# A recurrent linear-attention stack gated by experts: attention weights as one minus an exponential, keys kept as saturating integers, split products for "up" and for half b's norms, a feature-major opening, new hand-written orders

## The chip, the cores and the metric

One Trainium2 chip, all 8 cores. The kernel is launched once on every core with the same program and its own tokens; the cores do not talk to each other. The metric is the device time of the slowest core in microseconds (us).

## What is computed

Two sequences of 1024 tokens with 128 features. Each token is normalised (`xn`), then two branches use it:

```python
for i in range(8):                       # attention stack, 16 heads of 64 = 1024 features
    Q  = elu(x @ Wq[i] + bq[i]) + 1
    Kf = elu(x @ Wk[i] + bk[i]) + 1
    V  = x @ Wv[i] + bv[i]
    KV, sumK = sum_s(Kf * V), sum_s(Kf)          # over all 1024 tokens of the sequence
    att = Q * KV / (Q * sumK + 1e-6)
    x  = layer_norm(gelu(att @ Wo[i] + bo[i]) + x) * ln1_s + ln1_b
    h  = gelu(x @ W1[i] + b1[i])                 # 128 -> 512
    x  = layer_norm(gelu(h @ W2[i] + b2[i]) + x) * ln2_s + ln2_b
g = silu(experts(xn))                    # 32 experts of 64, the 4 best of the 4 best groups, and a shared one
out = x_in + x * g
```

`KV` and `sumK` are sums over a whole sequence, so nothing of `att` can be finished before every token's key of that layer is done.

## The kernel before

Four cores share a sequence. Each keeps the state of all 1024 tokens feature-major (128 features on partitions, tokens along the free dimension) and computes seven layers for all of them; in the last layer the queries and all that follows them are done only for its own 256 tokens. The tokens are cut into half a and half b of 512. The 1024 attention features are 8 blocks (j = 0 to 7) of 128. A unit is one block of one half: a tile of 128x512.

For each unit of q, k and v TensorE forms three products into one PSUM bank (L647 to L649): weights and state are split into an upper fp32r part and a remainder. `out`, `up`, `down` and the products with `centre` and `average` in the norms take fp32 operands as they are (L668, L694, L701, L680, L686); the trace shows each fp32 product as two instructions. There are 8 banks, and `BANK_STEPS` (L458) says which step fills which.

- Keys: `exp_k` (ScalarE, L769); for six of the eight blocks `clamp_k` (VectorE, min with 1, L935) and `phi_k` (L943, max with x+1, summed into `part_k`); for blocks 2 and 4 `relu_k` (ScalarE, L775) and `phi_k` (L951). `kv` (L959) multiplies by v and sums into `part_kv`.
- Queries: `exp_q` (ScalarE, L782), `curve_q` (VectorE, L965: min with 1, times 2^24, written as an integer), `phi_q` (L971: max with x+1), `lnphi` (ScalarE Ln, L787).
- When all keys of four blocks are there: `sums` (L978, L981), `lnc` (L794), `half` (L986). With these Q/(Q+c) is written as (1 + tanh((ln Q + ln c)/2))/2: `tanh` (ScalarE, L800). The constant part goes into a bias: `mean` (L992 to L999), `scale_wo` (VectorE, L1011, multiplies Wo), `wsum` (GpSimd, L857, three halvings), `const` (TensorE, L674), `bias_y` (L1017).
- Then for each half: `out` (L668), `gelu_y` (ScalarE, L815), `sum1` (L1055), `centre1`, `square1` (L829), `var1`, `ln_var1` (L834), `rstd1` (L839), `norm1` (L1071), `mid` (L1077), `up`, `hidden` (L820), `down`, `gelu_down` (L824), `sum2` (L1060), and the second norm in the same way, then `state_hi`, `state_lo` (L1083, L1087), on which the next layer's projections wait.
- The experts run beside it: three of 16 pairs and the shared one per layer from layer 1 on (`pair_up`, `pair_tanh`, `pair_sigmoid`, `pair_silu`, `pair_product`), and their weights are spread over partitions by a product with a selection matrix (`pair_spread`, L726, then `pair_weigh`, L1041).
- The next layer's weights: `upper_k`, `upper_v`, `upper_q`, `split_q` on VectorE (L1095 to L1104), `split_k`, `split_v` on GpSimd (L849).

What sets the order: each engine runs a list written out by hand (`PE_ORDER`, `ACT_ORDER`, `DVE_ORDER`, `POOL_ORDER`, L383 to L452), once per layer, with another for the last layer. `k:3_b` is block 3 of half b; a trailing `-` means that the step belongs to the layer before. Engines meet only by semaphores, so a step that waits holds all that stand behind it on its engine. ScalarE loads a table set (L756) whenever the next function is not in the loaded one; Exp and Ln share one set (`EXP_LN`), Gelu and Tanh another (`GELU`):

```python
if kind in ("exp_k", "exp_q", "lnphi", "lnc", "ln_var1", "rstd1", "ln_var2", "rstd2"):
    use(EXP_LN)
elif kind in ("tanh", "gelu_y", "hidden", "gelu_down", "pair_tanh", "gate_tanh"):
    use(GELU)
```

By these lists the sets change 14 times in each of layers 1 to 6. Before the layers an opening (L129 to L300, a block of its own) loads the tokens token-major, forms the norm on VectorE, transposes the result on TensorE and splits the first weights. At the end the own part of the state is gated, transposed back on TensorE (L1112, L747) and added to the input (L1115). SyncE issues all loads of the layers; ScalarE issues the first ones.

## Time and profile before

| | us |
|---|---|
| three runs: median (lowest, highest) | 648.99 (647.73, 667.5) |
| the profiled execution's own time | 646.81 |
| its span (core 3 of 8; the cores lie between 640.3 and 645.0) | 645.0 |
| busy in the span: PE, ACT, DVE, POOL | 583.5, 573.5, 492.9, 69.1 |

All rows below come from the one profiled execution, core 3, whose span is 1.8 us shorter than its own time. Durations of successive operations on one engine overlap a little in the records: the start of the next is what an operation really costs its engine.

### The profile page before, as it was taken

What the parts mean: (1) busy time and instruction counts of PE and PEld (TensorE: products, weight loads), DVE (VectorE), ACT (ScalarE), POOL (GpSimd) and SP (SyncE); (2) the same over time, 40 slices, a digit from 0 to 9 for tenths busy, and PEclk for the clock granted to TensorE, in tenths of its full rate; (3) what the DMA queues carried; (4) which work ended last, traced back from release to release, by engine and by line L of the source; (5) the groups of instructions that cost most, each with busy time, mean ns of one, the idle gap of its engine ahead of it and who ended that gap; (6) DMA issues with size and microseconds to landing.
All of it is one profiled execution on the core that took longest, in us unless ns stands there. A gap on an engine that the chain in (4) does not pass through costs nothing. (4 is left out here: it accounts for less than half of the span.)

```text
span 645.0 us, 7340 instructions; the slowest of 8 cores (640.3 to 645.0 us)
## 1 busy us (share of the span) xinstructions
PE 583.5 (90%) x1896; PEld 351.7 (55%) x1896; DVE 492.9 (76%) x1284; ACT 573.5 (89%) x853; POOL 69.1 (11%) x72
## 2 busy tenths in 40 slices
PE   0598899989999899998999989999899998998875
PEld 0476434765457644675446754467544675435664
DVE  6699875997669966699567995689945899467942
ACT  3489889999899998999989999899998999989655
POOL 5100120001200012000130001300013000130010
PEclk9999999999999999998999999999999998999989
DMA  6520102001120011200012000220003100111000
GB/s 187 163 95 0 33 18 96 17 1 33 51 67 15 1 33 49 82 2 1 33 49 83 2 0 34 60 72 2 17 16 85 47 2 1 42 62 33 1 1 8
DMA packets 14089, 25.64 MB, mean 40 GB/s; under 512 B 2112, under 2 KB 3552, under 8 KB 13792
## 3 DMA queue, kind: packets, MB, share of 16 engines
q1 hardware_dynamic: 12752, 23.21, 11.7%
q10 hardware_dynamic: 1296, 1.97, 1.1%
q8 instruction: 15, 0.25, 0.2%
q14 instruction: 26, 0.21, 0.1%
HBM read 25.04 MB, written 0.13 MB: 39 GB/s over the span
## 5 line engine op out<-in xcount | busy, mean ns | idle before, releaser
L756 ACT ACT_TABLE_LOAD x106 | 136.0, 1283 | 2.7 <-PEq L124 0.9
L668 PE MATMUL bank<-query,wo_scaled 128*128 128x512 f32 (+1 forms) x240 | 108.1, 590 | 4.5 <-DVE part_kv L959 2.2
L769 ACT ACTIVATE phi_k<-bank,table_f 128x512 f32<-128x512 f32 x128 | 85.2, 691 | 7.9 <-PE bank L649 5.2
L959 DVE CUSTOM_DVE_ANT_0 phi_k<-phi_k,bank 128x512 f32<-128x512 f32 x128 | 85.4, 682 | 0.0
L971 DVE SCALAR_TENSOR_TENSOR query<-bank,bias_q,query 128x512 f32<-128x512 f32 (+1 forms) x120 | 85.1, 727 | 0.1
L782 ACT ACTIVATE query<-bank,table_f 128x512 f32<-128x512 f32 (+1 forms) x120 | 79.1, 679 | 3.2 <-PE bank L649 2.1
L800 ACT ACTIVATE query<-query,half_ln_c 128x512 f32<-128x512 f32 (+1 forms) x120 | 75.0, 696 | 1.8 <-DVE half_ln_c L986 1.7
L787 ACT ACTIVATE query<-query 128x512 f32<-128x512 f32 (+1 forms) x120 | 71.6, 620 | 2.7 <-DVE query L971 2.6
L668 PEld LDWEIGHTS bank<-query,wo_scaled 128*128 128x128 f32 x240 | 45.8, 195 | 49.4 <-issue 36.7
L943 DVE SCALAR_TENSOR_TENSOR phi_k<-bank,bias_k,phi_k 128x512 f32<-128x512 f32 x96 | 71.0, 745 | 0.9
L647 PE MATMUL bank<-state_h,wq_h 128*128 128x512 f32 (+1 forms) x120 | 51.9, 433 | 17.6 <-DVE phi_k L943 17.1
L647 PE MATMUL bank<-state_h,wk_h 128*128 128x512 f32 x128 | 56.2, 439 | 8.5 <-PEq L124 5.7
L647 PE MATMUL bank<-state_h,wv_h 128*128 128x512 f32 x128 | 60.9, 476 | 1.6 <-DVE part_kv L959 0.7
L694 PE MATMUL bank<-mid,up 128*128 128x512 f32 (+1 forms) x120 | 56.0, 580 | 3.0 <-issue 2.2
L701 PE MATMUL bank<-hidden,ff 128*128 128x512 f32 (+1 forms) x120 | 56.8, 587 | 0.0
L857 POOL TENSOR_TENSOR wo_scaled_sum<-wo_scaled 128x512 f32<-128x512 f32 x8 | 10.9, 1360 | 411.0 <-DVE wo_scaled L1011 411.0
L649 PE MATMUL bank<-state_l,wv_h 128*128 128x512 f32 x128 | 53.1, 414 | 0.0
L648 PE MATMUL bank<-state_h,wv_l 128*128 128x512 f32 x128 | 52.8, 413 | 0.0
L649 PE MATMUL bank<-state_l,wk_h 128*128 128x512 f32 x128 | 51.1, 399 | 0.0
L648 PE MATMUL bank<-state_h,wk_l 128*128 128x512 f32 x128 | 50.9, 398 | 0.0
L965 DVE TENSOR_SCALAR query<-query 128x512 int32<-128x512 f32 (+1 forms) x120 | 48.2, 411 | 3.0 <-ACT query L782 3.0
L935 DVE TENSOR_SCALAR phi_k<-phi_k 128x512 f32<-128x512 f32 x96 | 39.8, 421 | 12.3 <-ACT phi_k L769 12.3
(165 smaller groups left out, 972.8 us busy)
## 6 DMA issues: line engine op xcount, KB each, us to landing
wo<-in_wo SPq DMA_DIRECT2D x16, 256.0 KB, 2.6
raw_k<-in_wqkv SPq DMA_DIRECT2D x14, 256.0 KB, 2.7
raw_v<-in_wqkv SPq DMA_DIRECT2D x14, 256.0 KB, 3.0
raw_q<-in_wqkv SPq DMA_DIRECT2D x14, 256.0 KB, 3.7
w<-in_w SPq DMA_DIRECT2D x1, 2176.0 KB, 17.2
ff<-in_ff SPq DMA_DIRECT2D x8, 256.0 KB, 2.7
up<-in_ff SPq DMA_DIRECT2D x7, 256.0 KB, 2.6
w<-in_w SPq DMA_DIRECT2D x1, 1088.0 KB, 5.7
```

The lines of the kernel that those rows point to most:

```text
L647: pe.matmul(o, w_h[m][g][:, cols], state_h[:, at], start=True, stop=False)
L648: pe.matmul(o, w_l[m][g][:, cols], state_h[:, at], start=False, stop=False)
L649: pe.matmul(o, w_h[m][g][:, cols], state_l[:, at], start=False, stop=True).then_inc(ready, 1)
L668: pe.matmul(bank_of(kind, 0, h)[:, 0:n], wg[:, b, :], query[u % RING_Q][:, 0:n], start=(b == 0), stop=(b == CB - 1)).then_inc(out_done[h], 1)
L756: sc.preload_act_table_set(name)
L769: sc.activation(phi_k[u % RING_K][:, :], bank_of("k", b, h)[:, :], ACT.Exp, bias=table_f[:, layer, 1, b:b + 1]).then_inc(exp_k_done, 1)
L782: sc.activation(query[u % RING_Q][:, 0:n], bank_of("q", b, h)[:, 0:n], ACT.Exp, scale=1.0 / Q_STEPS, bias=table_f[:, layer, 0, b:b + 1]).t ...
L787: sc.activation(query[u % RING_Q][:, 0:n], query[u % RING_Q][:, 0:n], ACT.Ln, bias=Q_FLOOR)\
L800: sc.activation(query[u % RING_Q][:, 0:n], query[u % RING_Q][:, 0:n], ACT.Tanh, scale=0.5, bias=half_c[:, b:b + 1]).then_inc(tanh_done, 1)
L943: v.scalar_tensor_tensor(out=place[:, :], in0=bank_of("k", b, h)[:, :], scalar=bias_k1[:, layer, b:b + 1], in1=place[:, :], op0=ALU.add, o ...
L959: v.tensor_tensor_reduce(place[:, :], place[:, :], bank_of("v", b, h)[:, :], 1.0, 0.0, ALU.mult, ALU.add, part_kv[:, h, b:b + 1]).then_inc ...
L971: v.scalar_tensor_tensor(out=place, in0=bank_of("q", b, h)[:, 0:n], scalar=bias_q1[:, layer, b:b + 1], in1=place.bitcast(I32), op0=ALU.add ...
```

## The change

The attention weight is written another way: with phi = Q and c = sumK/1e-6, c phi/(1 + c phi) = 1 - exp(-ln(1 + c phi)). So `lnphi` and `tanh` become `ln_q` (Ln with scale c read from a [128,1] tile, bias 1) and `inv_q` (Exp of minus that); both are in the table set `EXP_LN`. `lnc` and `half` go, `sums` makes `slope`. `ln_q` needs `slope`, where `lnphi` needed nothing of the sums. The sign goes into `minus_mean` and `bias_y`.

Keys are scaled by 2^31 and the exponential is written as an integer that saturates, so `clamp_k` and `relu_k` go: `phi_k` is one operation for all blocks. For this the raw key and query weights are scaled on GpSimd (`scale_k`, `scale_q`), `upper_q` becomes a copy and `split_q` goes to GpSimd.

`up` becomes three products of split operands (`upper_up` on VectorE, `split_up` on GpSimd, `mid_hi` and `mid_lo` in place of `mid`). The norms of half b take two products of split operands (`upper1`, `lower1`, `sq_upper1`, `sq_lower1` and the same with 2, all on VectorE). The opening loads the tokens feature-major and does its norm with `centre` and `average` on TensorE, in the same block as the layers. `pair_spread` goes: the expert weights are written to device memory and read back, spread, by DMA. `pair_up` and `hidden`, `down` of half b run into the next layer. The result is formed and stored feature-major. All lists are new, with one of their own for layer 0. By them the sets change 6 times in each of layers 0 to 6 and 9 times in the last. The core of it:

```diff
-                    elif kind == "lnphi":
-                        sc.wait_ge(phi_q_done, u + 1)
-                        sc.activation(query..., query..., ACT.Ln, bias=Q_FLOOR)
-                    elif kind == "tanh":
-                        sc.wait_ge(half_done, 2 * layer + b // 4 + 1)
-                        sc.activation(query..., query..., ACT.Tanh, scale=0.5, bias=half_c[:, b:b + 1])
+                elif kind == "ln_q":
+                    sc.wait_ge(slope_done, 2 * layer + b // 4 + 1)
+                    sc.wait_ge(phi_q_done, u + 1)
+                    sc.activation(query..., query..., ACT.Ln, bias=1.0, scale=slope[:, b:b + 1])
+                elif kind == "inv_q":
+                    sc.wait_ge(ln_q_done, u + 1)
+                    sc.activation(query..., query..., ACT.Exp, scale=-1.0)
...
-                        v.tensor_scalar(phi_k..., phi_k..., 1.0, None, ALU.min)            # clamp_k
+                    sc.activation(phi_k[u % RING_K][:, :].bitcast(I32), bank_of("k", b, h)[:, :], ACT.Exp,
+                                  scale=1.0 / K_STEPS, bias=bias_ke[:, layer, b:b + 1])
+                    v.scalar_tensor_tensor(out=place[:, :], in0=bank_of("k", b, h)[:, :],
+                                           scalar=bias_k1[:, layer, b:b + 1], in1=place[:, :].bitcast(I32),
+                                           op0=ALU.add, op1=ALU.max, accum_out=part_k[:, h, b:b + 1])
...
+                elif kind in ("scale_k", "scale_q"):                                       # GpSimd
+                    pool.wait_ge(raw_in[m][b], 16 * (layer + 2))
+                    pool.tensor_scalar(raw[m][b][:, :], raw[m][b][:, :], steps_, 1.0, ALU.mult, ALU.mult)
...
+                elif kind in ("upper_k", "upper_q", "upper_v"):                            # VectorE
+                    v.wait_ge(raw_scaled[m][b], layer + 1)                                 # (k and q)
+                    v.tensor_copy(w_h[m][b][:, :], raw[m][b][:, :])
...
-                        pe.matmul(bank_of(kind, b, h)..., up[:, cols], mid[:, at], start=True, stop=True)
+                    pe.matmul(o, up_h[:, cols], part_h[:, at], start=True, stop=False)
+                    pe.matmul(o, up_l[:, cols], part_h[:, at], start=False, stop=False)
+                    pe.matmul(o, up_h[:, cols], part_l[:, at], start=False, stop=True)
...
+        SPLIT_SUMS, SPLIT_SQUARES = [(0, 1), (1, 1)], [(0, 1), (1, 1)]
+                        pe.matmul(o, centre[:, :], part_h[:, at], start=True, stop=False)
+                        pe.matmul(o, centre[:, :], part_l[:, at], start=False, stop=True)
...
+                elif kind == "scale_gate":
+                    v.scalar_tensor_tensor(out=scaled..., in0=bank_of("centre2", None, 0)..., in1=gate..., ...)
+                elif kind == "finish":
+                    v.tensor_tensor(scaled[:, :], scaled[:, :], y[:, 0:OWN], ALU.mult)
+                    v.tensor_tensor(result[:, :], scaled[:, :], base[:, :], ALU.add)
```

The new lists of layers 1 to 6 (PE, ACT, DVE, POOL):

```diff
+        PE
+            up:2_b- up:3_b- centre2_a- down:0_b- var2_a- down:1_b- down:2_b- down:3_b- pair_up:0 turn_weights- k:0_a
+            k:1_a v:0_a q:0_a centre2_b- q:1_a k:2_a k:3_a k:4_a var2_b- q:2_a v:1_a q:3_a k:5_a v:2_a q:4_a k:6_a
+            k:7_a v:3_a k:0_b v:4_a v:5_a k:1_b k:2_b v:6_a q:5_a k:3_b v:7_a k:4_b q:6_a v:0_b k:5_b k:6_b v:1_b
+            k:7_b q:7_a v:2_b q:0_b v:3_b v:4_b q:1_b v:5_b v:6_b v:7_b q:2_b out:0_a out:1_a q:3_b q:4_b q:5_b q:6_b
+            out:2_a q:7_b out:0_b out:3_a out:1_b out:4_a out:5_a const out:6_a out:2_b out:3_b out:7_a out:4_b
+            out:5_b out:6_b out:7_b centre1_a pair_up:1 var1_a centre1_b pair_up:2 var1_b up:0_a up:1_a up:2_a up:3_a
+            down:0_a down:1_a down:2_a down:3_a up:0_b up:1_b
+
+        ACT
+            hidden:1_b- hidden:2_b- hidden:3_b- square2_a- ln_var2_a- rstd2_a- gelu_down_b- pair_tanh:0 exp_k:0_a
+            exp_k:1_a exp_q:0_a square2_b- exp_q:1_a exp_k:2_a exp_k:3_a ln_var2_b- rstd2_b- exp_q:2_a exp_k:4_a
+            exp_k:5_a exp_k:6_a exp_q:3_a exp_q:4_a exp_k:7_a exp_k:0_b exp_k:1_b exp_k:2_b exp_q:5_a exp_k:3_b
+            exp_k:4_b exp_q:6_a ln_q:0_a ln_q:1_a exp_k:5_b exp_k:6_b ln_q:2_a inv_q:0_a exp_k:7_b ln_q:3_a exp_q:7_a
+            inv_q:1_a inv_q:2_a exp_q:0_b inv_q:3_a ln_q:4_a exp_q:1_b ln_q:5_a ln_q:6_a inv_q:4_a exp_q:2_b
+            inv_q:5_a inv_q:6_a ln_q:7_a ln_q:0_b exp_q:3_b inv_q:7_a inv_q:0_b exp_q:4_b ln_q:1_b exp_q:5_b
+            inv_q:1_b exp_q:6_b ln_q:2_b exp_q:7_b ln_q:3_b inv_q:2_b inv_q:3_b ln_q:4_b ln_q:5_b inv_q:4_b ln_q:6_b
+            inv_q:5_b inv_q:6_b ln_q:7_b inv_q:7_b gelu_y_a gelu_y_b square1_a ln_var1_a square1_b rstd1_a ln_var1_b
+            rstd1_b hidden:0_a pair_tanh:1 hidden:1_a hidden:2_a hidden:3_a gelu_down_a pair_tanh:2 hidden:0_b
+
+        DVE
+            route:3- route:4- route:5- pair_silu:2- pair_product:2- route:6- route:7- route:8- norm2_a- state_hi_a-
+            state_lo_a- sum2_b- weight_columns- pair_sigmoid:0 upper2_b- pair_silu:0 lower2_b- pair_product:0
+            phi_k:0_a phi_k:1_a kv:0_a sq_upper2_b- cut_q:0_a sq_lower2_b- cut_q:1_a phi_q:0_a phi_q:1_a phi_k:2_a
+            phi_k:3_a norm2_b- kv:1_a phi_k:4_a kv:2_a state_hi_b- cut_q:2_a state_lo_b- phi_k:5_a phi_k:6_a
+            cut_q:3_a kv:3_a phi_k:7_a kv:4_a phi_q:2_a phi_k:0_b kv:5_a kv:6_a phi_k:1_b phi_q:3_a phi_k:2_b
+            phi_k:3_b cut_q:4_a sums:0 kv:7_a kv:0_b phi_k:4_b phi_q:4_a cut_q:5_a phi_k:5_b kv:1_b phi_q:5_a
+            phi_k:6_b cut_q:6_a phi_k:7_b kv:2_b kv:3_b sums:1 mean:0 phi_q:6_a kv:4_b scale_wo:0 cut_q:0_b cut_q:7_a
+            phi_q:7_a phi_q:0_b kv:5_b cut_q:1_b kv:6_b kv:7_b cut_q:2_b phi_q:1_b phi_q:2_b cut_q:3_b mean:1
+            scale_wo:1 cut_q:4_b phi_q:3_b cut_q:5_b cut_q:6_b phi_q:4_b phi_q:5_b bias_y pair_weigh:0 phi_q:6_b
+            cut_q:7_b phi_q:7_b sum1_a upper_up sum1_b upper1_b lower1_b upper_v:0 upper_q:0 sq_upper1_b norm1_a
+            sq_lower1_b mid_hi_a mid_lo_a norm1_b pair_weigh:1 route:0 upper_q:1 upper_k:0 route:1 pair_sigmoid:1
+            mid_hi_b route:2 pair_weigh:2 mid_lo_b upper_v:1 pair_silu:1 pair_product:1 pair_sigmoid:2 sum2_a
+            upper_k:1
+
+        POOL
+            split_v:1- split_q:0- split_k:0- split_q:1- split_k:1- split_v:0- wsum split_up scale_k:0 scale_k:1
+            scale_q:1 scale_q:0
+
```

The opening in the new list of VectorE, and SyncE's loads in the order in which it issues them:

```diff
+            centre tables split_first:3 split_first:2 upper_up split_first:0 first_norm_a first_hi_a first_lo_a ...
+   SyncE: tokens a, raw_k1, tokens b, raw_v0, raw_v1, gw, gb, wo0, wo1, up, ff2   (ScalarE: raw_k0, tables, raw_q0, raw_q1)
```

## Rows read from the trace of the kernel before

**Rows 1.** Windows of one layer: busy time of each engine, in two parts.
```profile
core 3: us, PE busy (x) PEld busy (x) DVE busy (x) ACT busy (x) POOL busy (x), PEclk, DMA share, GB/s
184.00:231.40 47.40, 44.77 (x166) 31.13 (x165) 45.27 (x130) 46.66 (x74) 0.00 (x0) 0.96 0.06 17
231.40:263.80 32.40, 32.40 (x82) 14.33 (x80) 17.20 (x32) 28.99 (x39) 8.04 (x7) 1.00 0.19 58
```
**Rows 2.** Timeline of VectorE: start, duration; half a's state and the sums.
```profile
183.28 0.74 DVE L1087 SCALAR_TENSOR_TENSOR state_l<-state,table_g,state_h 128x512 fp32r<-128x512 f32 x1
...
224.72 0.16 DVE L978 TENSOR_TENSOR sum_k<-part_k 128x4 f32<-128x4 f32 x1
...
263.02 0.74 DVE L1087 SCALAR_TENSOR_TENSOR state_l<-state,table_g,state_h 128x512 fp32r<-128x512 f32 x1
...
580.18 0.74 DVE L1087 SCALAR_TENSOR_TENSOR state_l<-state,table_g,state_h 128x512 fp32r<-128x512 f32 x1
```
**Rows 3.** Timeline of ScalarE after the sums, in the same layer.
```profile
227.46 4.40 ACT L800 ACTIVATE query<-query,half_ln_c 128x512 f32<-128x512 f32 x7
...
233.17 1.67 ACT L787 ACTIVATE query<-query 128x512 f32<-128x512 f32 x3
...
237.34 0.69 ACT L815 ACTIVATE y<-bank,bias_y 128x512 f32<-128x512 f32 x1 [0.72 <-PE bank L668]
...
246.97 0.69 ACT L820 ACTIVATE hidden<-bank,table_g 128x512 f32<-128x512 f32 x1
...
255.51 0.69 ACT L824 ACTIVATE y<-bank,table_g 128x512 f32<-128x512 f32 x1 [0.47 <-PE bank L701]
...
258.21 0.60 ACT L829 ACTIVATE y<-bank 128x512 f32<-128x512 f32 x1 [0.29 <-PE bank L680]
```
**Rows 4.** Groups by line and form: count, busy us, mean ns, idle before.
```profile
L756 ACT ACT_TABLE_LOAD x106 | 136.0, 1283 | 2.7 <-PEq L124 0.9
...
L971 DVE SCALAR_TENSOR_TENSOR query<-bank,bias_q,query 128x512 f32<-128x512 f32 x112 | 81.2, 745 | 0.0
...
L935 DVE TENSOR_SCALAR phi_k<-phi_k 128x512 f32<-128x512 f32 x96 | 39.8, 421 | 12.3 <-ACT phi_k L769 12.3
...
L775 ACT ACTIVATE relu_k<-bank,table_f 128x512 f32<-128x512 f32 x32 | 22.0, 688 | 2.8 <-PE bank L649 2.6
```
**Rows 5.** Timeline of TensorE's weight loads: fp32 (L668), then fp32r (L649, L647).
```profile
240.33 0.19 PEld L668 LDWEIGHTS bank<-query,wo_scaled 128*128 128x128 f32 x1 [0.24 <-issue]
...
240.75 0.19 PEld L668 LDWEIGHTS bank<-query,wo_scaled 128*128 128x128 f32 x1 [0.24 <-issue]
...
195.36 0.19 PEld L647 LDWEIGHTS bank<-state_h,wv_h 128*128 128x128 f32 x1
195.59 0.19 PEld L648 LDWEIGHTS bank<-state_h,wv_l 128*128 128x128 f32 x1
```
**Rows 6.** Timeline of GpSimd and VectorE where both run, and a one-input GpSimd operation.
```profile
248.12 1.26 POOL L849 TENSOR_TENSOR wv_l<-raw_v,wv_h 128x512 fp32r<-128x512 f32 x1 [13.88 <-DVE wv_h L1095]
248.29 1.64 DVE L1104 SCALAR_TENSOR_TENSOR wq_l<-raw_q,wq_h 128x512 fp32r<-128x512 f32 x1
...
239.19 0.69 DVE L1104 SCALAR_TENSOR_TENSOR wq_l<-raw_q,wq_h 128x512 fp32r<-128x512 f32 x1
...
4.09 2.15 POOL L276 TENSOR_SCALAR_AFFINE_SELECT select<-select 32x2048 f32<-32x2048 f32 x1
```
**Rows 7.** Timeline of the opening: tokens in, query weights in, first projection.
```profile
5.44 0.69 DVE L182 TENSOR_REDUCE mean<-x 128x4 f32<-128x512 f32 x1 [5.44 <-DMA x<-in_x]
...
22.50 0.43 DVE L207 TENSOR_SCALAR wq_h<-raw_q 128x512 fp32r<-128x512 f32 x1 [1.44 <-DMA raw_q<-in_wqkv]
...
26.10 0.77 PE L647 MATMUL bank<-state_h,wk_h 128*128 128x512 f32 x1 [5.66 <-PEq L124]
```
**Rows 8.** Timeline of VectorE at the end: the last norm and the result.
```profile
638.61 0.48 DVE L1071 SCALAR_TENSOR_TENSOR state<-bank,table_g,y 128x256 f32<-128x256 f32 x1 [3.50 <-ACT y L839]
...
642.33 0.42 DVE L1115 TENSOR_TENSOR result<-x_own,bank 128x256 f32<-128x256 f32 x1 [0.53 <-PE bank L747]
```

1819 lines of the change are left out of this document (936 added, 883 removed), and 16 rows, old and new, of the table BANK_STEPS.

## The prediction

> **What bounds the kernel now.** I first read the page's shares: TensorE and ScalarE are both near nine tenths busy, so neither alone tells what ends a layer. Next the timeline of VectorE, for the moment at which half a's split state is ready (`state_lo_a`, end of L1087), on which the next layer's projections wait. It comes at 184.0 us for layer 1, 263.8 for layer 2 and 580.9 for layer 6 [rows 2]; the five layers between take (580.18 - 183.28)/5 = 79.4 us each. Then the windows of one layer, cut where the projections end [rows 1]: in the first 47.4 us ScalarE is busy 46.7 and VectorE 45.3; in the last 32.4 us TensorE never stops, ScalarE is busy 29.0 and VectorE 17.2. So the first part is held by VectorE and ScalarE together, the second by TensorE and a long chain (out, norm, up, down, norm) in which each step waits for the last.
>
> Layer 2 cuts into three stages, which I use below:
> - A, from `state_lo_a` (184.0) to the second `sums` (224.7): 40.7 us [rows 2].
> - B, from there to the end of `gelu_y_a` (237.34 + 0.69 = 238.0): 13.3 us [rows 2, 3].
> - C, from there to the next `state_lo_a` (263.8): 25.7 us [rows 2, 3].
> Together 79.7.
>
> **The change, part by part.**
>
> *Work on ScalarE.* The lists load tables 106 times before and 51 times after: 55 x 1.283 = 71 us less; 32 `relu_k` at 0.688 are 22 us less [rows 4]. Ln and Exp take the place of Ln and Tanh one for one. This is 93 us of an engine, not of the time: about two thirds of it lies where something else ends the stage.
>
> *Stage A* becomes VectorE's alone. I counted the steps of both lists between the same two marks. Before: 12 `clamp_k`, 16 `phi_k`, 13 `curve_q`, 13 `phi_q`, 12 `kv`. After: 16, 7, 6 and 12 of the last four, no clamps; `upper2_b`, `lower2_b`, `sq_upper2_b`, `sq_lower2_b` are new. One-input SBUF operations last 0.421 us and those with a PSUM operand 0.745 [rows 4], and the next starts some 0.08 earlier, so 0.34 and 0.67. Gone: 18 x 0.34 + 7 x 0.67 = 10.8. Added: two copies and two subtractions, 2 x 0.34 + 2 x 0.61 (0.69 less 0.08 [rows 6]) = 1.9. A = 40.7 - 8.9 = 31.8 us. The 6 cuts and 7 `phi_q` are not saved but put off to B, under ScalarE's work. TensorE must give 16 k, 12 v and 8 q here at 3 x 0.23 = 0.70 us [rows 5]: 25 us, hidden. ScalarE has some 20 us, hidden.
>
> *Stage B* grows. Ln now needs the slope, so no `ln_q` of blocks 4 to 7 of a, nor any of b, can start before the sums. By the list 12 `ln_q`, 12 `inv_q` and 7 `exp_q` stand between the slope and `gelu_y_a`, where before there were 12 operations (7 tanh, 3 Ln, two small ones) and three loads. Seven tanh with a pointer bias took 4.40 us, 0.63 each; three Ln without a pointer 1.67, 0.56 each [rows 3]. I price `ln_q` and `exp_q`, which read pointers, at 0.63 and `inv_q` at 0.56: 19 x 0.63 + 12 x 0.56 = 18.7. With a table load of 1.28, `gelu_y_a` 0.69 and 0.1 for the slope, B = 20.8 us, 7.5 more than before. Both ends: all at 0.56 gives 19.4; 0.2 lost in each of 12 handovers from Ln to Exp of one tile gives 23.2. VectorE has 9 cuts, 10 `phi_q`, 4 `kv` and the small sums (about 15 us), TensorE 16 `out` at 2 x 0.43 = 0.86 (13.7 [rows 5]) and the last v and q (7): both fit, TensorE just.
>
> The ScalarE: Activation LUTs page of the Trainium skill (What ACT_TABLE_LOAD costs) has each [128,1] pointer operand add 93 ns to an ACTIVATE; the trace agrees roughly, with 0.07 between the two kinds [rows 3]. By its figure B would be 19 x 0.02 = 0.4 us longer.
>
> *Stage C* loses two loads in its middle. Before, `hidden:0_a` starts at 246.97 (8.9 after `gelu_y_a`), `gelu_down_a` at 255.51: 8.5 us in which stand four `hidden`, b's `ln_var1`, `rstd1` and a load on each side [rows 3]. After, b's norm comes before `hidden:0_a`: b's chain (sum, two halves, centre, square, two halves, average, Ln, Exp, load) has twelve steps and about 9.0 us, so the start stays. Then four `hidden` paced by `up` at 0.70, one `pair_tanh` and a last `down` of 0.86: 4.2 us in place of 8.5. From the end of `gelu_down_a` to `square2_a` it was 2.0 us (256.20 to 258.21 [rows 3]); now `pair_tanh` and four `hidden` of b stand between, 3.4 us. `mid_lo` adds nothing more, since b's chain is the later one. C = 25.7 - 4.3 + 1.4 = 22.8.
>
> *TensorE* per layer: eight `up` 0.86 to 0.70, four norm products of b 0.86 to 0.47, three spreads gone at 0.43: 4.1 us less. It needed about 73 and needs about 69, below the 75 to 76 that A, B and C give, so this only fits B and C together. It costs nothing and gives little.
>
> *GpSimd* goes from 7 to 14 operations a layer: four `scale`, two `split_q`, one `split_up` more. `upper_q:0` on VectorE waits for `scale_q:0`, the last of five behind `upper_up`, and behind it stand `sq_upper1_b` and `norm1_a`. A two-input operation takes 1.26; the one-input one on 2048 elements takes 2.15 [rows 6], a quarter of which is 0.54. Scaling costs between 0.54 and 1.26 a piece; I take 0.8, nearer the one-input row. Then `scale_q:0` ends 2.6 + 3.2 = 5.8 us into C, where `sq_upper1_b` could start at 4.5: 1.0 us after what the norm of b has to spare. With 0.54 it is nothing, with 1.26 it is 2.8. C = 23.8.
>
> Sum for a layer: 31.8 + 20.8 + 23.8 = 76.4 in place of 79.7: 3.3 us, 20 us over six layers.
>
> *Opening.* Tokens were there at 5.4 us, the first projection began at 26.1 [rows 7]. After: centre, square, average, Ln, Exp, product, two halves for a, about 9 us by the same rows with TensorE slow at first. But `first_norm_a` stands behind `upper_up`, which waits for `up`, the tenth load of 256 KB. The last query weights came at 22.5 [rows 7] with the 2.2 MB of expert weights in front; those now go last. I take 15 for `up` and 17 for the first projection (ends: 14.5, the chain alone, and 22, nothing gained by the order): 9 us. Layer 0 is a layer like the others, with `gelu_y_a` ahead of seven of b's Exp and Ln but one more pair of loads, and b's norm of the opening inside: 5 us.
>
> *Last layer and end.* Twelve clamps gone, four split steps added: 2 us. From the last `norm2` to the result's end it was 642.75 - 638.61 = 4.1 us [rows 8] (load, tanh, gate, product, transpose, sum); now two 256-wide operations of 0.42: 3.2 less. `mid_lo` costs 0.5. Together 5 us. The output DMA stays.
>
> Sum: 9 + 5 + 20 + 5 = 39 us; 646.8 - 39.3 = 607.5, say 607 us. The profiled execution is 2 us under the median shown, within its spread.
>
> **Rivals.**
> 1. *The order packs better than my serial chain.* For it: before, TensorE was full in C and ScalarE 98% in A [rows 1], and both are relieved. If a layer comes down to TensorE's 69 with 3 us of waits, 72.2: six more times 4.2, 582 us.
> 2. *The slope wait eats the gain.* B is 23.2 and the scaling costs 2.8: a layer is 31.8 + 23.2 + 25.6 = 80.6; with 14 and 5 gained at the ends and 5 lost in the middle, 633 us. Against it: in the Ln and tanh runs ScalarE has no gaps [rows 3].
> 3. *GpSimd blocks VectorE; slower.* Next to a GpSimd subtraction the same VectorE operation took 1.64 instead of 0.69 [rows 6]. Seven more GpSimd operations are up to 7 x 1.26 = 8.8 us a layer. If all of it lands on VectorE where it is the bound, a layer takes 85: 607 + 7 x 8.8 = 668 us. From 5.6 us a layer on the gain is gone, from 7.5 on it is measurably slower. Against: `phi_k`, `kv` and `phi_q` read one operand from PSUM, and most GpSimd work lies in C, where VectorE is half idle [rows 1]. The SBUF — State Buffer page of the Trainium skill (Who interferes with whom) says that the two share a port pair under an exclusive lock, which 2-port copies and operations with two SBUF inputs need; the 1.64 agrees, and by this rule the cuts and `lower` steps are held, the `phi` steps not.
> 4. *It does not do what it says*: the spread expert weights come back late from memory and hold SyncE's next loads, or `upper_up` holds VectorE past 22 us, and the middle gives nothing: 640 us. Against: the spreads of a layer are loaded one layer ahead of their use.
>
> **Chances.** Forecast 607 (own range 594 to 622): 0.56. Rival 1: 0.18. Rival 2: 0.18, of which 0.05 over 636. Rival 3: 0.05, of which 0.03 over 662. Rival 4: 0.03. A measurement of this kernel tells about 2% from no change: 636 and 662. Faster: 0.56 + 0.18 + 0.13 = 0.87; within: 0.05 + 0.02 + 0.03 = 0.10; slower: 0.03. The range for 8 in 10 leaves out the lower tail of rival 1 and the upper half of rival 2: 582 to 632.
>
> **What would show it.** Right: `state_lo_a` 76 us apart; VectorE full in A and ScalarE without gaps in B; 51 table loads; `gelu_y_a` some 21 us behind the sums, not 13; first projection near 17. Wrong: GpSimd scaling near 1.3 us or `sq_upper1_b` waiting on `upper_q`; cuts of over 0.6 us beside GpSimd (rival 3); Ln after Exp with gaps (rival 2); periods near 72 (rival 1).

## The result and the profile after

The ratio of the two kernels' times is 0.9715 [0.970, 0.973]: with 647.9 us before, that is 629.4 us after, 18.5 us less, where 607 (41 less) had been forecast. The direction was right, the size was not: 629.4 lies above the forecast's own range (594 to 622), and near rival 2's 633.

In seven of after's ten executions, the profiled one among them (its cores 2, 3, 6 and 7), some cores had a granted clock near 0.93 or less and were some 8 us or more longer, so the ratios here are of executions without this and I read core 4 of every kernel (before 640.3 us, after 624.0).

The stages are cut as in the prediction; all times below are of core 4 and from the timelines of VectorE (`state_lo_a`, second `sums`) and ScalarE (`gelu_y_a`). Each entry of A, B and C is the mean of six layers, in us; C in the fourth column is that of the four middle ones, one by one.

| kernel | A | B | C | C, four middle layers | first `state_lo_a` | after the last one | span |
|---|---|---|---|---|---|---|---|
| before | 40.7 | 12.9 | 25.7 | 25.7 25.7 25.7 25.7 | 101.7 | 63.2 | 640.3 |
| forecast | 31.8 | 20.8 | 23.8 | | | | |
| after | 30.4 | 20.6 | 27.2 | 26.9 27.1 25.7 27.1 | 96.1 | 58.8 | 624.0 |

A and B came out near the forecast, A 1.4 us shorter still. C did not: it grew by 1.5 instead of shrinking by 1.9. Its mean of six, 27.2, also holds layers 1 and 6, which are longer than the four middle ones (28.4 and 28.3). The windows of one layer, in the columns of [rows 1], here cut at A, B and C:

```profile
core 4: us, PE busy (x) PEld busy (x) DVE busy (x) ACT busy (x) POOL busy (x), PEclk, DMA share, GB/s
176.70:207.00 30.30, 29.48 (x120) 22.02 (x121) 30.27 (x83) 22.37 (x36) 0.00 (x0) 1.00 0.34 101
207.00:227.60 20.60, 20.60 (x64) 11.37 (x62) 16.18 (x43) 20.49 (x35) 2.70 (x3) 1.00 0.02 7
227.60:254.50 26.90, 22.50 (x65) 12.58 (x64) 17.92 (x32) 18.31 (x26) 12.37 (x11) 0.94 0.29 87
```

In A VectorE is busy 30.27 of 30.30 us. In B ScalarE is, 20.49 of 20.60. In C no engine is full (TensorE 22.5 of 26.9), and it is the one stage with a granted clock below 1: what holds it is a chain of waits. Its landmarks on ScalarE stand in the timeline below, which answers to [rows 3]: `gelu_y_a`, the Ln of b's norm, the first `hidden`, `gelu_down_a`, `square2_a`.

```profile
226.90 0.69 ACT L719 ACTIVATE y<-bank,bias_y 128x512 f32<-128x512 f32 x1
...
236.54 0.60 ACT L738 ACTIVATE y<-bank 128x512 f32<-128x512 f32 x1 [2.75 <-PE bank L569]
237.17 0.63 ACT L743 ACTIVATE y<-y 128x512 f32<-128x512 f32 x1
237.81 1.28 ACT L652 ACT_TABLE_LOAD   x1
239.11 0.69 ACT L724 ACTIVATE hidden<-bank,table_g 128x512 f32<-128x512 f32 x1
...
244.84 0.69 ACT L728 ACTIVATE y<-bank,table_g 128x512 f32<-128x512 f32 x1 [2.75 <-PE bank L589]
...
249.20 0.60 ACT L733 ACTIVATE y<-bank 128x512 f32<-128x512 f32 x1 [0.89 <-PE bank L560]
```

From the end of `gelu_y_a` (227.59) to `hidden:0_a` it is 11.5 us, forecast 8.9 + 1.0 = 9.9. From there to `gelu_down_a` 5.7, forecast 4.2. From its end to `square2_a` 3.7, forecast 3.4. The rest, to `state_lo_a` at 254.46, is 5.3, before 5.6. So the excess lies in two places: ahead of `hidden:0_a`, and between it and `gelu_down_a`. For the first, VectorE's timeline in the same stretch:

```profile
229.41 1.38 DVE L1074 CAST part_h<-y 128x512 fp32r<-128x512 f32 x1
230.82 0.98 DVE L1078 TENSOR_TENSOR part_l<-y,part_h 128x512 fp32r<-128x512 f32 x1
231.72 0.83 DVE L1128 CAST wv_h<-raw_v 128x512 fp32r<-128x512 f32 x1
233.63 0.43 DVE L1128 CAST wq_h<-raw_q 128x512 fp32r<-128x512 f32 x1 [1.08 <-POOL raw_q L768]
233.98 0.42 DVE L1083 CAST part_h<-y 128x512 fp32r<-128x512 f32 x1
...
236.09 0.75 DVE L1107 SCALAR_TENSOR_TENSOR part_l<-mid,table_g,part_h 128x512 fp32r<-128x512 f32 x1
```

The first two are `upper1_b` and `lower1_b`, L1083 is `sq_upper1_b`, the last is `mid_lo_a`. The copies at 233.63 and 233.98 show what such a copy takes alone: 0.42. `upper1_b` took 1.38, and `wq_h` (`upper_q:0`) waited 1.08 for the scaling, with `sq_upper1_b` right behind it. GpSimd's timeline:

```profile
228.79 1.71 POOL L781 TENSOR_TENSOR up_l<-up,up_h 128x512 fp32r<-128x512 f32 x1 [8.46 <-DVE up_h L1133]
230.47 1.80 POOL L768 TENSOR_SCALAR raw_k<-raw_k 128x512 f32<-128x512 f32 x2
232.24 1.36 POOL L768 TENSOR_SCALAR raw_q<-raw_q 128x512 f32<-128x512 f32 x2
```

`upper1_b` runs beside `split_up`, which ends at 230.50, and is done 0.29 after that. The last scaling, `scale_q:0`, ends at 233.60, and `upper_q:0` starts. TensorE, meanwhile, waits for b's split square, and then `up` starts slowly:

```profile
235.80 0.47 PE L568 MATMUL bank<-part_h,average 128*128 128x512 f32 x1 [2.30 <-DVE part_l L1087]
...
236.94 0.76 PE L581 MATMUL bank<-part_h,up_h 128*128 128x512 f32 x1 [0.44 <-issue]
237.50 0.63 PE L582 MATMUL bank<-part_h,up_l 128*128 128x512 f32 x1
237.93 0.63 PE L583 MATMUL bank<-part_l,up_h 128*128 128x512 f32 x1
...
240.04 0.40 PE L582 MATMUL bank<-part_h,up_l 128*128 128x512 f32 x1
240.27 0.40 PE L583 MATMUL bank<-part_l,up_h 128*128 128x512 f32 x1
...
241.21 3.60 PE L589 MATMUL bank<-hidden,ff 128*128 128x512 f32 x8
```

Starts are 0.43 us apart up to 239.63 and 0.23 from 240.04 on: TensorE was granted 1.2 GHz after the 2.30 us without work, and then 2.4 GHz again. The third of the middle layers' values in the table, 25.7, belongs to layer 4, the one of the six in which the clock did not fall. And from the first `up` to `gelu_down_a` TensorE has no gap at all: the four `down` of half a (eight instructions, 3.6 us) stand behind the four `up`, whatever ScalarE does. The first `up`, at 236.94, starts 0.44 us after b's `average` products are done (236.50) and 0.10 after the end of `mid_lo_a` (236.84): it is `mid_lo_a` that it waits for.

The groups that answer to [rows 4] (core 4): 51 table loads, as counted; Ln with a pointer scale 0.72, Exp without one 0.63; the scaling 0.87 for keys and 0.70 for queries, 0.79 in the mean (0.8 forecast).

```profile
L674 ACT ACTIVATE query<-query,slope 128x512 f32<-128x512 f32 x112 | 78.4, 722 | 0.3
L678 ACT ACTIVATE query<-query 128x512 f32<-128x512 f32 x112 | 66.9, 631 | 0.2
L652 ACT ACT_TABLE_LOAD x51 | 65.4, 1283 | 0.9
...
L768 POOL TENSOR_SCALAR raw_k<-raw_k 128x512 f32<-128x512 f32 x14 | 12.0, 874 | 0.0
...
L768 POOL TENSOR_SCALAR raw_q<-raw_q 128x512 f32<-128x512 f32 x14 | 9.5, 698 | 6.9 <-DMA raw_q<-in_wqkv 6.9
```

The opening, answering to [rows 7]: query weights in at 13.29, `upper_up` at 15.42, `first_norm_a` at 16.36, first projection at 18.63.

```profile
13.29 0.43 DVE L980 TENSOR_SCALAR wq_h<-raw_q 128x512 fp32r<-128x512 f32 x1 [3.12 <-DMA raw_q<-in_wqkv]
...
15.42 0.42 DVE L1133 CAST up_h<-up 128x512 fp32r<-128x512 f32 x1
...
16.36 0.68 DVE L956 TENSOR_TENSOR state<-bank,y 128x512 f32<-128x512 f32 x1
```

```profile
18.63 0.79 PE L502 MATMUL bank<-state_h,wq_h 128*128 128x512 f32 x1 [1.49 <-DVE state_l L965]
```

### The profile page after: what moved, and what is told of

The parts are those of the page before. It is cut to its first block and busy times, and to the rows that moved or that the text cites. A ratio compares the mean times of both kernels' runs of the same rounds, so it can differ in the third digit from the quotient of the medians.

```text
span 638.0 us, 7196 instructions; the slowest of 8 cores (624.0 to 638.0 us)
## 1 busy us (share of the span) xinstructions
PE 578.7 (91%) x1922; PEld 375.2 (59%) x1922; DVE 500.1 (78%) x1227; ACT 479.9 (75%) x749; POOL 112.6 (18%) x116
## 5 line engine op out<-in xcount | busy, mean ns | idle before, releaser
L660 ACT ACTIVATE phi_k<-bank,bias_k_exp 128x512 int32<-128x512 f32 x128 | 86.9, 689 | 45.8 <-PE bank L504 43.4
L543 PE MATMUL bank<-query,wo_scaled 128*128 128x512 f32 (+1 forms) x240 | 112.3, 611 | 2.6 <-DVE part_kv L889 1.6
L880 DVE SCALAR_TENSOR_TENSOR phi_k<-bank,bias_k,phi_k 128x512 f32<-128x512 f32 x128 | 93.3, 745 | 1.7 <-ACT phi_k L660 1.5
L669 ACT ACTIVATE query<-bank,table_f 128x512 f32<-128x512 f32 (+1 forms) x120 | 79.9, 674 | 17.6 <-PE bank L504 16.9
L674 ACT ACTIVATE query<-query,slope 128x512 f32<-128x512 f32 (+1 forms) x120 | 82.2, 707 | 6.8 <-DVE query L898 5.5
L502 PE MATMUL bank<-state_h,wq_h 128*128 128x512 f32 (+1 forms) x120 | 55.9, 466 | 6.0 <-DVE state_l L965 4.4
L502 PE MATMUL bank<-state_h,wk_h 128*128 128x512 f32 x128 | 54.2, 424 | 4.2 <-DVE state_l L1118 3.6
L894 DVE TENSOR_SCALAR query<-query 128x512 int32<-128x512 f32 (+1 forms) x120 | 54.8, 466 | 0.6 <-ACT query L669 0.6
L502 PE MATMUL bank<-state_h,wv_h 128*128 128x512 f32 x128 | 53.3, 417 | 1.5 <-DVE part_kv L889 1.1
L503 PE MATMUL bank<-state_h,wq_l 128*128 128x512 f32 (+1 forms) x120 | 48.3, 403 | 0.0
L504 PE MATMUL bank<-state_l,wq_h 128*128 128x512 f32 (+1 forms) x120 | 48.2, 402 | 0.0
## 6 DMA issues: line engine op xcount, KB each, us to landing
w<-in_w SPq DMA_DIRECT2D x1, 2176.0 KB, 12.9
```

Of the source, the lines that this page charges most:

```text
L502: pe.matmul(o, w_h[m][g][:, cols], state_h[:, at], start=True, stop=False)
L503: pe.matmul(o, w_l[m][g][:, cols], state_h[:, at], start=False, stop=False)
L504: pe.matmul(o, w_h[m][g][:, cols], state_l[:, at], start=False, stop=True).then_inc(ready, 1)
L543: pe.matmul(bank_of(kind, 0, h)[:, 0:n], wg[:, b, :], query[u % RING_Q][:, 0:n], start=(b == 0), stop=(b == CB - 1)).then_inc(out_done[h], 1)
L660: sc.activation(phi_k[u % RING_K][:, :].bitcast(I32), bank_of("k", b, h)[:, :], ACT.Exp, scale=1.0 / K_STEPS, bias=bias_ke[:, layer, b:b + ...
L669: sc.activation(query[u % RING_Q][:, 0:n], bank_of("q", b, h)[:, 0:n], ACT.Exp, scale=1.0 / Q_STEPS, bias=table_f[:, layer, 0, b:b + 1]).t ...
```

## The experiments

My theory after the result: C is too long for four reasons. Half b's split norm puts VectorE steps into a chain that others wait for; GpSimd holds VectorE there; the scalings come late; and the waits bring TensorE's clock down. The rival: C is held by ScalarE, TensorE and the order, and the new VectorE steps are hidden. All kernels below are the changed kernel with one edit. The ratio is to the kernel before, as above (after: 0.9715 [0.970, 0.973]).

**e1, scalings earlier.** GpSimd's cycle:

```diff
-            ... split_v:0- wsum split_up scale_k:0 scale_k:1 scale_q:1 scale_q:0
+            ... split_v:0- scale_k:0 scale_k:1 scale_q:1 scale_q:0 wsum split_up
```

> Changed kernel with the four GpSimd scalings of a layer moved ahead of wsum, so that they run in stages A and B and not at the start of stage C. Port theory (GpSimd's work at the start of C holds VectorE: upper1_b took 1.38 us for 0.42, lower1_b 0.98, upper_v:0 0.83, and upper_q:0 then waited 1.08 for the scaling): stage C falls from about 27 us to 25 to 25.5, upper_q:0 waits for nothing, A and B grow by at most 1; the time falls from about 629 to 618 to 622 us. Clock theory alone (TensorE at half clock in C) and chain theory alone (b's norm simply has too many steps): C stays within 0.5 us of 27 and the time within 3 us of 629.

Measured: 0.9682 [0.9658, 0.9706]; that is 627.3 us; C 26.7 instead of 27.2, A and B as they were. This is inside what the clock and chain theories allowed, and far from the port theory's 25 to 25.5. But the edit moves only the scalings: `split_up` still runs at the start of C, and `upper1_b` still takes 1.37 beside it.

**e2, no scaling.**

```diff
-                    pool.tensor_scalar(raw[m][b][:, :], raw[m][b][:, :], steps_, 1.0, ALU.mult, ALU.mult)
+                    pass
```

> Changed kernel without the GpSimd scaling of the key and query weights of layers 1 to 7: that part of the computation is left out, everything else is as it was. Port theory: stage C loses 2 us a layer, the time is 615 to 619 us, a little below the kernel that only moves the scaling. Chain theory: C loses only the 1.08 us wait of upper_q:0 or less, 622 to 627 us. Clock theory alone: no change, unless the shorter wait of TensorE ahead of var1_b also takes away the fall to half clock.

The kernel leaves the scaling of the weights out, and so computes other keys and queries than the rest. Measured: 0.9674 [0.9649, 0.9699], 626.8 us; C 26.5. So the scaling's place costs 0.5 us of C. Its being there at all costs no more than 0.2, and the times of e1 and e2 are not told apart. It is a small part.

**e3, both norms of half b in fp32.**

```diff
-        SPLIT_SUMS, SPLIT_SQUARES = [(0, 1), (1, 1)], [(0, 1), (1, 1)]
+        SPLIT_SUMS, SPLIT_SQUARES = [], []
```

and the eight VectorE steps are skipped.

> Changed kernel with the norms of half b back on single fp32 products: upper1, lower1, sq_upper1, sq_lower1 and the same with 2 left out on VectorE. Chain theory: b's chain in C loses four VectorE steps (2.1 us free of waits) and gains 0.8 us of TensorE, A loses 1.9 us of VectorE: about 3 us a layer, 608 to 612 us. Port theory: the same steps were the ones that stood behind GpSimd (3.0 us in the trace), so C loses 2.2 us and A up to 1.9: 603 to 612 us. If neither holds, and the split norms were worth their 1.6 us of TensorE a layer, the time is 629 or above.

Measured: 0.9581 [0.9557, 0.9606], 620.8 us; C 25.1, A 31.1 (up 0.7). The split norms cost more than they save, by 8.6 us, though both theories had asked for 17 us or more: A did not shrink with its four steps, it grew.

**e4, TensorE kept busy.** Four products of 128x256 into the bank that `var1_b` then overwrites, ahead of its wait:

```diff
+                            for _ in range(4):
+                                pe.matmul(o[:, 0:OWN], centre[:, :].bitcast(F32), x_own_t[:, :], start=True, stop=True)
                         pe.wait_ge(sq_lower[h], split_turn(SPLIT_SQUARES, layer, k, h))
```

> Changed kernel with four idle products (128x256 fp32, results overwritten) ahead of the wait of var1_b on TensorE, where it stood still for 2.3 us: 1.7 us of products into a gap of 2.3. Clock theory: the granted clock no longer falls to half in the up products right after, those go at 0.23 us and not 0.43, stage C loses 1.3 us in the layers that had the fall, the time falls by 6 to 9 us to 620 to 623. Port and chain theory: C and the time stay within 2 us.

Measured: 0.9646 [0.9625, 0.9667], 625.0 us, where 620 to 623 was expected; C is 26.3 in the mean of six and 25.6, 25.6, 25.6 and 25.7 in the middle layers, the value of after's one layer without a fall. The timeline of TensorE in e4:

```profile
235.20 1.89 PE L570 MATMUL bank<-x_own_t,centre 128*128 128x256 f32 x8
237.57 0.51 PE L572 MATMUL bank<-part_h,average 128*128 128x512 f32 x1 [0.48 <-DVE part_l L1091]
...
238.80 0.47 PE L585 MATMUL bank<-part_h,up_h 128*128 128x512 f32 x1 [0.49 <-issue]
239.11 0.39 PE L586 MATMUL bank<-part_h,up_l 128*128 128x512 f32 x1
239.34 0.39 PE L587 MATMUL bank<-part_l,up_h 128*128 128x512 f32 x1
```

`var1_b` comes no sooner than before, but TensorE has worked up to 0.48 us ahead of it, and `up` starts with its products 0.23 us apart. So the fall is an effect of the wait. `hidden:0_a` still comes 11.5 us after `gelu_y_a`, and `gelu_down_a` 4.6 us after that instead of 5.7: 1.1 us of the fall's price lie here.

**e5, norm 1 of half b alone in fp32.**

```diff
-        SPLIT_SUMS, SPLIT_SQUARES = [(0, 1), (1, 1)], [(0, 1), (1, 1)]
+        SPLIT_SUMS, SPLIT_SQUARES = [(1, 1)], [(1, 1)]
```

> The first norm of half b goes back to one fp32 product each for centre and average, so upper1_b, lower1_b, sq_upper1_b and sq_lower1_b go from stage C; the second norm of b, whose four steps stand in stage A, stays split. With all eight steps gone C fell from 27.2 to 25.1 us (core 4, mean of six layers) and A rose from 30.4 to 31.1. Theory (the gain of the run without any split lies wholly in C, and A lost by the longer fp32 products of norm 2): C 25.1, A 30.4, six times 2.1 less, 629.4 - 12.6 = 617 us. Rival (the two norms share the gain, and A rose for another reason): half of the 8.5 us, 625 us, with A at 31.1 again.

Measured: 617.15 us, 0.9519 [0.9494, 0.9545]; A 30.4, B 20.6, C 25.1 (24.6 in each middle layer), the numbers of the theory. The whole loss lies in norm 1, in C; in A the split second norm is worth its steps, with 30.4 against the 31.1 of e3. ScalarE's landmarks of the same layer in e5:

```profile
236.88 0.69 ACT L724 ACTIVATE hidden<-bank,table_g 128x512 f32<-128x512 f32 x1
...
242.26 0.69 ACT L728 ACTIVATE y<-bank,table_g 128x512 f32<-128x512 f32 x1 [2.59 <-PE bank L589]
```

`gelu_y_a` ended at 227.64, so `hidden:0_a` came 9.2 us after it instead of 11.5. But from there to `gelu_down_a` it is 5.4 us with the clock at 2.4 GHz, where e4 has 4.6 and I had 4.2: `hidden:0_a` starts sooner after the first `up`, and `gelu_down_a` then waits for the queue of `down` behind `up` on TensorE. That queue again begins 0.10 us after `mid_lo_a` (its end is at 235.65), after 1.47 us in which TensorE did nothing:

```profile
235.75 0.47 PE L581 MATMUL bank<-part_h,up_h 128*128 128x512 f32 x1 [1.47 <-issue]
```

**e6, GpSimd out of C.** `upper_up` moves on VectorE behind the second `sums`, and on GpSimd `split_up` and the scalings go ahead of `wsum`:

```diff
-            ... sums:1 mean:0 ... phi_q:7_b sum1_a upper_up sum1_b
+            ... sums:1 upper_up mean:0 ... phi_q:7_b sum1_a sum1_b
```

> No work is left out. upper_up moves on VectorE from behind sum1_a to behind the second sums of the layer (stage B), and on GpSimd split_up and the four scalings stand ahead of wsum, so that GpSimd is idle at the start of C. Theory (GpSimd's subtraction for up holds VectorE's copies and subtractions of half b: upper1_b took 1.38 instead of 0.42, lower1_b 0.98 instead of 0.69, and upper_q waits 1.1 for the scaling): the three fall to their lone durations, var1_b comes 2 to 2.5 us sooner, TensorE's clock does not fall before up, C 27.2 to about 25.0, and B rises by at most 0.5 us for the GpSimd work beside the cuts: 629.4 - 6 x 1.9 = 618 us. Rival (the chain through ScalarE and TensorE holds C, and VectorE has room): as with the scalings alone, 627 us. Second rival: GpSimd beside VectorE in B costs as much as it saves in C: 629 us, with B near 22.5.

Measured: 637.18 us, 0.983 [0.9804, 0.9856]: slower than after. C did shrink (25.8; 24.6 in the layers without a fall), but B rose from 20.6 to 22.8 in every layer. I had bounded that rise at 0.5 in the theory; the second rival had B right (22.5), though not the time (629). VectorE and GpSimd at the start of B in e6:

```profile
212.77 1.20 DVE L919 TENSOR_TENSOR ratio<-sum_kv,inverse 128x4 f32<-128x4 f32 x1
214.01 0.54 DVE L921 SCALAR_TENSOR_TENSOR minus_mean_v<-ratio,minus_bv 128x4 f32<-128x4 f32 x1
...
215.74 1.08 DVE L932 TENSOR_TENSOR wo_scaled<-wo,minus_mean_v 128x512 f32<-128x512 f32 x1
```

```profile
212.66 1.30 POOL L781 TENSOR_TENSOR up_l<-up,up_h 128x512 fp32r<-128x512 f32 x1 [35.97 <-DVE up_h L1133]
213.91 1.21 POOL L768 TENSOR_SCALAR raw_k<-raw_k 128x512 f32<-128x512 f32 x2
```

A product of 128x4 numbers, 0.16 us in the mean of e7, took 1.20 beside `split_up`, and ScalarE waited 1.9 us in B for `phi_q` steps behind it. Moving GpSimd's work only moves the place where it holds VectorE.

**e7, `up` as one fp32 product.**

```diff
-                    pe.matmul(o, up_h[:, cols], part_h[:, at], start=True, stop=False)
-                    pe.matmul(o, up_l[:, cols], part_h[:, at], start=False, stop=False)
-                    pe.matmul(o, up_h[:, cols], part_l[:, at], start=False, stop=True).then_inc(up_ready[h], 1)
+                    pe.matmul(o, up[:, cols], mid_o[:, at], start=True, stop=True).then_inc(up_ready[h], 1)
```

`mid_o` is `mid` plus its bias in fp32; `mid_lo`, `upper_up` and `split_up` go, and SyncE loads `up` behind the projections, when both halves have used it.

> The up product is one fp32 product again (0.86 us instead of 3 x 0.23): mid_lo, upper_up and split_up are gone, and up is loaded when both halves have used it. TensorE gets 8 x 0.16 = 1.3 us more a layer, most of it in C, where up and down of half a follow each other without a gap. Theory (what the split up costs VectorE and GpSimd ahead of it is more than what TensorE saves): upper1_b back at 0.42, mid_lo 0.7 less ahead of up, no clock fall, C 27.2 - 1.4 (clock) - 1.0 (upper1_b) - 0.7 (mid_lo) + 1.3 = 25.4, and layer by layer 1.8 less: 618 us. Rival (the split up is a gain, as it was priced in the prediction: 1.3 us of a bound TensorE): C 28.5, 637 us.

Measured: 620.64 us, 0.9574 [0.9549, 0.9599]; C 26.0, and 25.0 in two of the middle layers; the clock still fell in the other two. Before the layers it gains as well, since `upper_up` is gone from VectorE's opening too: the first projection came at 18.4 in the mean of the eight cores, after's at 19.7. The group of `upper1_b` and `upper2_b` shows the port free again, 424 ns where after has 830:

```profile
L1078 DVE CAST part_h<-y 128x512 fp32r<-128x512 f32 x14 | 5.9, 424 | 0.3
```

```profile
L1074 DVE CAST part_h<-y 128x512 fp32r<-128x512 f32 x14 | 11.6, 830 | 0.3
```

(the first of e7, the second of after). The scalings, no longer held up behind `split_up`, run in B here, so that GpSimd is idle at the start of C. The split `up` takes 1.3 us a layer off TensorE and yet is a loss of 9 us in all, with what it brings to VectorE and GpSimd counted in.

**e8, the clamps back.** Twelve integer minima a layer on VectorE ahead of `phi_k`:

```diff
+                    v.tensor_scalar(place[:, :].bitcast(I32), place[:, :].bitcast(I32), K_STEPS, None, ALU.min)
```

> Puts twelve clamps of key exponentials a layer back on VectorE (an integer minimum in place ahead of phi_k, for blocks 0, 1, 3, 5, 6, 7 of each half), with no ScalarE work. Theory (stage A is VectorE's alone, at 0.34 us for each one-input operation): A 30.4 to 34.5 us, B and C as they are, over seven layers 7 x 4.1 = 29 us more: 658 us. Rival (half of them lie in gaps of VectorE, or ScalarE was as late): 643 us, with A below 33.

Measured: 666.95 us, 1.0296 [1.0269, 1.0322]; A 34.8, so 4.4 us for twelve or 0.37 each (0.34 expected), B and C unchanged. Stage A is VectorE's alone. The total is 9 us over the expectation, which had set 4.1 us down for seven layers, where all eight have the clamps. Layers 1 to 6 paid 4.4 each, the last layer 5.5 (64.3 against 58.8), and layer 0 5.9: the first `state_lo_a` is at 103.5 in the mean of the eight cores, after's at 97.6. (On core 4 it is 103.7 against 96.1, but 2.1 of this is a later first projection.)

**e9, e5 and e7 together.**

> The edits of e5 and of e7 together: norm 1 of half b and the up product both as single fp32 products. On core 4, e5 took C from 27.2 to 25.1 and e7 to 26.0, A and B stayed (30.4 and 20.6). Theory (both shorten the same chain, from b's sum to hidden:0_a, so that their gains overlap where they end the clock fall, 1.0 to 1.4 us of it, and add elsewhere): C about 24.5, 6 x 0.6 below e5: 613 us. Rival (they add fully): C 23.9, 609 us. Second rival (with b's chain gone, TensorE holds C and the longer up products cost 1.3 us a layer): 624 us.

Measured: 611.49 us, 0.9439 [0.9408, 0.9469], the fastest of all, and faster than both kernels; it is the version to keep. C 24.5 (24.1 in each middle layer), as the theory had it; the time is 1.5 below its 613, which had not counted the opening, 1.3 us sooner on average as in e7. The gains overlap in C: 2.1 and 1.3 alone, 2.7 together, and in no layer does the clock fall. TensorE's longer fp32 products do not show.

**e10, the opening.** `first_norm_a`, `first_hi_a`, `first_lo_a` go ahead of `upper_up` and of two key splits.

```diff
-            centre tables split_first:3 split_first:2 upper_up split_first:0 first_norm_a first_hi_a first_lo_a
-            split_first:1 copy_own first_norm_b ...
+            centre tables split_first:3 split_first:2 first_norm_a first_hi_a first_lo_a split_first:0
+            split_first:1 copy_own first_norm_b upper_up ...
```

> Only the opening of VectorE and GpSimd: first_norm_a, first_hi_a and first_lo_a go ahead of upper_up and of the last two splits of the key weights, and split_up behind the value weights' splits. first_rstd_a ended at 14.53 us and first_norm_a began at 16.36, behind two splits and upper_up. Theory (VectorE's order holds the first projection, and only it): first projection at 18.6 - 1.8 = 16.8 us, the rest unmoved: 2 us less in all, 627.5 us, or 1 us if the key splits are then late for k:0_a. Rival (the query weights' splits and TensorE at half clock hold it): 18.6 us as before and the same time, 629.4.

Measured: 0.9694 [0.9669, 0.9719], 628.1 us, not told apart from after. On core 4 the first projection came at 17.73, 0.9 sooner, not 1.8: the query splits (ready at 15.54) still stand ahead of the norm. But core 4 is a core on which `up` came early in after. Over the eight cores the first projection lay between 18.4 and 20.8 in after, 19.7 in the mean, and lies between 16.7 and 18.7 in e10, 17.6 in the mean: 2.0 sooner, about what the theory said. The first `state_lo_a` keeps it, with 95.6 in the mean against 97.6.

**e11, all together: e9, the opening of e10 and the early scalings.**

```diff
-            ... split_v:0- wsum split_up scale_k:0 scale_k:1 scale_q:1 scale_q:0
+            ... split_v:0- scale_k:0 scale_k:1 scale_q:1 scale_q:0 wsum
```

> e9, the opening of e10 and the GpSimd order of e1 (scalings ahead of wsum) in one kernel; nothing is left out. Theory: what is left of the wait for scale_q in C (0.5 us a layer in e1) is hidden once b's norm needs nothing from VectorE in between, so e1 adds at most 0.3 us a layer: 613 - 2 (opening) - 2 = 609 us. Rival (the scalings beside VectorE in stage B slow the cuts as in e6, where B rose by 2.2): over 615 us.

Measured: 612.18 us, 0.9455 [0.9435, 0.9475]: no gain on e9, and 3 us over the expected 609. In e9 the scalings already run in B, ahead of the place where they held `upper_q:0`, and `upper_up` is already gone from the opening (first projection at 18.4 in the mean of the cores in e9, at 18.3 here), so that neither move finds a wait to remove; the rival's slower cuts did not appear (B 20.7).

**e12, no `split_up`.**

```diff
                 elif kind == "split_up":
+                    if layer:
+                        continue
```

The kernel computes all products, but from layer 1 on with a remainder of `up` that is not its own.

> Leaves out GpSimd's split_up from the second layer on, so that the lower part of the up weights stays that of layer 0; every product is still computed. It takes from C the one GpSimd operation of 1.7 us that runs beside upper1_b and lower1_b. Theory (the port's share in C's excess): upper1_b 1.38 to 0.42, lower1_b 0.98 to 0.69, upper_v 0.83 to 0.42, the scalings start 1.7 us sooner and upper_q no longer waits, so b's squares are split 1.1 us sooner, the clock no longer falls ahead of up: C 27.2 to 25.0, 616 us. Rival (upper1_b's delay is within the wait for centre1_b and square1_b): the gain is that of e1, 2 us: 627 us.

Measured: 628.47 us, 0.968 [0.9601, 0.9758]; by the time this decides nothing, the interval is too wide. By the stages of core 4 (span 619.0) C is 25.8: 24.6 in three middle layers, 25.9 in the fourth, where the clock fell; the forecast 25.0 holds only without a fall. VectorE's timeline shows the three durations as the theory had them, 0.43, 0.69 and 0.42, and the wait for the scaling gone:

```profile
230.44 0.43 DVE L1078 CAST part_h<-y 128x512 fp32r<-128x512 f32 x1
230.90 0.69 DVE L1082 TENSOR_TENSOR part_l<-y,part_h 128x512 fp32r<-128x512 f32 x1
231.51 0.42 DVE L1132 CAST wv_h<-raw_v 128x512 fp32r<-128x512 f32 x1
231.84 0.42 DVE L1132 CAST wq_h<-raw_q 128x512 fp32r<-128x512 f32 x1
```

But the edit takes more out of C than the expectation said. The scalings, which waited behind `split_up`, start not 1.7 us sooner but in B, and are done 4.8 us before `gelu_y_a` ends at 228.62. So e12 shows what all of GpSimd's work at the start of C costs, not what `split_up` costs:

```profile
221.32 1.20 POOL L770 TENSOR_SCALAR raw_k<-raw_k 128x512 f32<-128x512 f32 x2
222.49 1.37 POOL L770 TENSOR_SCALAR raw_q<-raw_q 128x512 f32<-128x512 f32 x2
```

The stages side by side:

| kernel | A | B | C | C, four middle layers | span |
|---|---|---|---|---|---|
| after | 30.4 | 20.6 | 27.2 | 26.9 27.1 25.7 27.1 | 624.0 |
| e1 | 30.5 | 20.6 | 26.7 | 26.5 26.5 26.5 26.4 | 624.7 |
| e2 | 30.6 | 20.6 | 26.5 | 26.3 26.1 26.3 26.1 | 623.2 |
| e3 | 31.1 | 20.6 | 25.1 | 24.6 24.6 24.6 24.6 | 619.1 |
| e4 | 30.4 | 20.6 | 26.3 | 25.6 25.6 25.6 25.7 | 620.0 |
| e5 | 30.4 | 20.6 | 25.1 | 24.6 24.6 24.6 24.6 | 613.6 |
| e6 | 30.5 | 22.8 | 25.8 | 24.6 25.9 26.1 24.6 | 632.2 |
| e7 | 30.4 | 20.6 | 26.0 | 26.0 25.0 25.0 26.1 | 616.6 |
| e8 | 34.8 | 20.6 | 27.3 | 27.1 27.1 26.9 27.0 | 664.0 |
| e9 | 30.5 | 20.7 | 24.5 | 24.1 24.1 24.1 24.1 | 606.6 |
| e10 | 30.4 | 20.6 | 27.3 | 27.1 27.1 25.7 27.1 | 624.6 |
| e11 | 30.4 | 20.7 | 24.6 | 24.1 24.1 24.2 24.3 | 607.1 |
| e12 | 30.7 | 20.6 | 25.8 | 24.6 24.6 24.6 25.9 | 619.0 |

In after, e6, e7 and e12 the middle layers in which the clock fell ahead of `up` are 0.9 to 1.5 us longer than those in which it did not. In e1 and e2 it fell in two of the four as well, and there it is 0.2 us at most. The timeline of VectorE in e1, in a layer without a fall, shows where the rest went: `sum2_a` (0.75 us alone) lasts 1.75 beside GpSimd's weight splits, and the step ahead of it 1.46.

```profile
324.63 1.46 DVE L1017 TENSOR_SCALAR silu<-silu 128x256 f32<-128x256 f32 x1 [1.63 <-ACT silu L710]
326.00 1.75 DVE L1069 SCALAR_TENSOR_TENSOR y<-mid,table_g,y 128x512 f32<-128x512 f32 x1
```

In after `sum2_a` is held too (1.78), but the step ahead of it is not (0.29). What this second place costs was not tried by itself.

The landmarks of C, in us from the end of `gelu_y_a` to the start of each step, in a middle layer without a fall (layer 4 of after, 3 of e1 and e7, 2 of the others). They agree within 0.02 us over such layers of one kernel:

| kernel | `sq_upper1_b` | first `up` | `hidden:0_a` | `gelu_down_a` |
|---|---|---|---|---|
| before | | 7.9 | 8.9 | 17.5 |
| forecast | | | 9.9 | 14.1 |
| after | 6.4 | 9.35 | 11.5 | 16.1 |
| e1, no scaling in C | 5.4 | 8.6 | 10.8 | 15.3 |
| e12, no GpSimd at the start of C | 5.1 | 8.4 | 10.4 | 15.0 |
| e7, the same and `up` fp32 | 5.1 | 7.65 | 10.4 | 15.0 |
| e5, b's norm 1 fp32 | | 8.1 | 9.2 | 14.6 |
| e9, e5 and e7 | | 7.3 | 9.2 | 14.5 |

Read down the column of `hidden:0_a`: the scalings in C cost 0.8 us of the start, GpSimd in all 1.1, and the split of norm 1, with GpSimd idle in both (e12, e9), another 1.2. In layer 2 of after, where the clock fell, `gelu_down_a` came at 17.25.

## Why the prediction was wrong, step by step

The sum was 9 + 5 + 20 + 5 = 39 us. On core 4 the span fell by 16.3. Term by term:

- *Stage A, 40.7 to 31.8.* Right, and 1.4 too cautious: 30.4. e8 gives 0.37 for a clamp where I had 0.34, which is 0.4 of it. The clamps also waited 12.3 us in 96 instructions for `exp_k` [rows 4], some 1.5 us a layer; I left that out of the sum. That it makes the other 1.0 is argued, not shown.
- *Stage B, 13.3 to 20.8.* Right: 20.6. The slope wait costs what was put on it, 7.7 us a layer. The two prices behind it, 0.63 and 0.56, came from merged rows, so from start to start, and that is what they compare with: an Ln of after keeps ScalarE 0.62 us (207.53 to 208.15) and an Exp 0.52 (209.94 to 210.46), though each lasts longer, 0.72 and 0.63.
- *Stage C, 25.7 to 23.8.* Here the prediction failed: 27.2, 3.4 us a layer and 20 us in all. The step that failed was "b's chain has twelve steps and about 9.0 us, so the start stays". With GpSimd out of the way (e12, e7) the start comes at 10.4, and with b's norm 1 as single fp32 products (e9) at 9.2. So 9.0 is nearer to what the unsplit norm takes; the two copies and two subtractions of the split cost 1.2 us more than its two shorter products (`centre` and `average`, 0.4 each) give back. The 1.0 that I added for GpSimd was right: 1.1. Its mechanism was right in part. `scale_q:0` ended 6.0 us into C (5.8 forecast) and `sq_upper1_b` waited on `upper_q:0`, which is one of the signs of being wrong that I had named; that `upper1_b` and `lower1_b` are held beside `split_up` I had not priced, and it is 0.35 us of the 1.1 (e1 against e12).
- *"`mid_lo` adds nothing more, since b's chain is the later one."* This failed too. b's `average` products end at 236.50, `mid_lo_a` at 236.84, and the first `up` waits for `mid_lo_a`; in e5 TensorE is idle 1.47 us ahead of it. VectorE takes its steps in order, so `mid_lo_a` bears every wait of b's norm that stands ahead of it.
- *The second term of C*, "four `hidden` paced by `up` at 0.70 and a last `down` of 0.86: 4.2", was mis-sized: 5.7, and 4.6 without the fall (e4). All four `down` queue behind all four `up`, so what counts is not the time from `hidden:0_a` but from the first `up`: 4 x 0.70 + 4 x 0.86 = 6.2 us of TensorE in a row, measured 6.7 in e4 (238.80 to 245.49) and 7.9 in after (236.94 to 244.84). To have `gelu_down_a` at the forecast's 14.1 the first `up` would have had to start at 7.9; it started at 9.35. The 3.15 us that layer 2 is late there are thus 1.5 of start, 0.45 of row and 1.2 of the clock.
- *TensorE's clock.* I had counted only TensorE's work ("costs nothing and gives little") and not that a wait in C, longer than any of before there, would leave `up` at 1.2 GHz. It fell in five of six layers of after. With TensorE filled (e4) C is 1.0 shorter in the mean of six, some 6 us over the layers; this is inside the 3.4 above, most of it in the second term. The time of e4 fell by 4.4 us.
- *Layers 1 and 6.* The forecast took all six layers to be alike, as they were in before (25.5 to 25.7). In after these two are 1.3 us longer from `square2_a` to `state_lo_a` (6.5 and 6.8 us, against 5.3), and e9 still has this (25.4 and 25.5, against 24.1). In layer 1 `norm2_a` starts at 174.67 right behind the routing's steps, which VectorE has ahead of it; in layer 6, which runs into the last layer's lists, `ln_var2_a` waits 0.96 us for TensorE. It is some 2.6 us of the 20, and no experiment tried it.
- *TensorE relieved by 4.1 us a layer.* It is, and it is worth nothing or less: e5 and e7 give back half of it between them (0.8 and 1.3 us a layer), and are 12 and 9 us faster.
- *Middle, 20 us:* A gave 10.3 a layer, B took 7.7, C took 1.5: 1.1 x 6 = 6.4.
- *Opening, 9 us:* 5.0 in the mean of the eight cores (first projection 24.7 to 19.7), 4.9 on core 4 (23.5 to 18.6). The 26.1 of [rows 7] is that of core 3, where the first projection came late; it is 1.4 above the mean. The other 2.7 are the first projection at 19.7 instead of 17: `upper_up`, ahead of `first_norm_a`, began at 16.2 in the mean, not at 15. e10, which takes it away from there, gives 2.0 of them back.
- *Layer 0, 5 us:* 0.7. From the first projection to the second `sums` it gained 9.6 (38.6 to 29.0), but from there to `gelu_y_a` it lost 2.3 and from `gelu_y_a` to `state_lo_a` 6.6 (25.4 to 32.0): besides C's excess it has b's remaining Ln and Exp in that stretch, which I had noted and not priced.
- *Last layer and end, 5 us:* 4.4 (63.2 to 58.8).

Of the rivals, rival 3 (GpSimd blocks VectorE) had the mechanism and too large a price: it happens where a copy or an operation on two SBUF tiles meets GpSimd, in B and C, and not in A, where GpSimd of after is idle. At the start of C all of GpSimd's work costs 1.1 us a layer. The SBUF — State Buffer page of the Trainium skill (Who interferes with whom) says that a copy in its two-port mode needs the port pair that GpSimd uses and that whoever has it holds it for a whole instruction. The trace agrees: `upper1_b` took 1.38 with `split_up` beside it and 0.43 without (e12), while `phi_q`, with one operand from PSUM, took 0.74 beside the scalings in B of e6 and 0.745 in the mean of before [rows 4]. Rival 2 came near in the time (633) for the wrong reason: B was not 23.2 but 20.6, and the scaling cost C no more than 0.7 (e2), not 2.8. Rival 1 was wrong about this order, though e9 shows a period of 75.7, half of the way from before's 79.3 to its 72.2.

## What to carry to other kernels

A split that makes a product cheaper pays only where the product's engine is the bound. In a chain of waits count what it adds to the chain, a copy and a subtraction before the product against 0.4 us saved in it: here undoing two such splits turned 629 us into 611. When a product waits for several things, price each of them to its end, and not only the one that looks longest: here it was `mid_lo`. When copies or two-input operations are added on VectorE, look at what GpSimd does in the same microseconds, and price them beside it. And take an opening, before and after, from several cores: here the first projection of one kernel lay up to 3.1 us apart on them.

## What the runs showed of the hardware

- A VectorE operation on 128x4 numbers, 0.16 us in the mean of e7, took 1.20 us beside a GpSimd subtraction of 1.30 (e6): a very small operation can be held as long as a large one.
- GpSimd's own operations stretch too: four scalings took 3.16 us beside VectorE's copies (after, 1.80 + 1.36), and 2.42 in B (e6, 1.21 + 1.21), where VectorE ran mostly `phi_q` and `kv` beside them; each row is a pair.
- TensorE was granted 1.2 GHz ahead of `up` after 2.30 us without work and some short gaps, and 2.4 GHz throughout the same stretch when four products filled them (e4).
